# K's split parts stored woven in 32-byte runs for the score matmuls of a decoder layer

**Profile.** How to read it: one execution, slowest core, us unless ns; L and a number is a source line. 1 busy time by engine, 2 the same in 40 slices (tenths; PEclk the granted TensorE clock), 3 DMA queues, 4 the chain that set the end, 5 groups by cost and what they waited for, 6 DMA issues and landing times.

```text
span 223.9 us, 4345 instructions; the slowest of 8 cores (222.5 to 223.9 us)
## 1 busy us (share of the span) xinstructions
PE 215.5 (96%) x1114; PEld 181.2 (81%) x1114; DVE 142.9 (64%) x324; ACT 121.6 (54%) x275; POOL 137.7 (61%) x146
## 2 busy tenths in 40 slices
PE   7599999999999999999999999999999999998995
PEld 6389888888888888888888888888888888676884
DVE  2475776575757665757884747474747477468473
ACT  2345776464646565656475656575656555155110
POOL 2426576767686979696978686868697924010500
PEclk9999999999999999999999999999999999999999
DMA  5944405784918060605050506050501010000002
GB/s 130 285 147 142 143 1 97 206 202 165 258 46 247 36 190 0 187 0 192 1 189 3 188 1 188 1 192 1 187 13 37 1 49 0 0 0 3 1 4 94
DMA packets 7609, 21.42 MB, mean 96 GB/s; under 512 B 1632, under 2 KB 2016, under 8 KB 7456
## 3 DMA queue, kind: packets, MB, share of 16 engines
q1 hardware_dynamic: 7296, 21.13, 31.6%
q10 hardware_dynamic: 288, 0.00, 0.1%
HBM read 20.61 MB, written 0.52 MB: 94 GB/s over the span
## 4 chain that ended last, share of the span: by engine, by line
PE 89%; DMA 3%; DVE 2%; ACT 2%; issue 1%; SPq 0%; POOL 0%; DVEq 0%; ACTq 0%; POOLq 0%
PE score_ps L458 19%; PE q_ps L429 6%; PE q_ps L430 6%; PE k_ps L430 6%; PE k_ps L429 6%; PE q_ps L431 6%; PE k_ps L431 6%; PE out_ps L429 3%; PE out_ps L430 3%; PE out_ps L431 3%; PE vc_ps L431 3%; PE vc_ps L430 3%; PE vc_ps L429 3%; DMA w_raw<-in_w_first 3%; PE k_ps L452 1%
## 5 line engine op out<-in xcount | busy, mean ns | idle before, releaser
L353 POOL TENSOR_TENSOR w_sp<-w_raw,w_sp 128x512 fp32r<-128x512 f32 x47 | 62.9, 1342 | 9.3 <-ACT w_sp L709 6.1
L886 DVE TENSOR_REDUCE negm<-score_ps 128x1 f32<-128x512 f32 x63 | 43.1, 690 | 33.8 <-PE score_ps L458 33.7
L743 ACT ACTIVATE E<-score_ps,negm 128x512 f32<-128x512 f32 x63 | 43.3, 691 | 25.6 <-DVE negm L886 25.4
L458 PE MATMUL score_ps<-qk 128*128 128x512 f32 x189 | 48.4, 391 | 0.0
L458 PEld LDWEIGHTS score_ps<-qk 128*128 128x128 f32 x189 | 34.4, 188 | 6.7 <-issue 0.2
L709 ACT ACTIVATE w_sp<-w_raw 128x512 fp32r<-128x512 f32 x48 | 30.0, 625 | 5.9 <-DMA w_raw<-in_w_first 5.9
L905 DVE SCALAR_TENSOR_TENSOR acc<-E,rz,acc 128x256 f32<-128x256 f32 x45 | 26.2, 582 | 8.2 <-DVE rz L893 8.2
L350 POOL TENSOR_TENSOR acc_sp<-acc,ones 128x256 fp32r<-128x256 f32 x15 | 9.2, 614 | 28.4 <-DVE acc L905 28.4
L429 PE MATMUL q_ps<-xT,w_sp 128*128 128x512 f32 x60 | 23.5, 392 | 0.0
L430 PE MATMUL q_ps<-xT,w_sp 128*128 128x512 f32 x60 | 23.5, 392 | 0.0
L431 PE MATMUL q_ps<-xT,w_sp 128*128 128x512 f32 x60 | 23.3, 389 | 0.0
(11 more groups left out here) (212 smaller groups left out, 422.4 us busy)
## 6 DMA issues: line engine op xcount, KB each, us to landing
w_raw<-in_wqkv SPq DMA_DIRECT2D x15, 768.0 KB, 5.8
wo_raw<-in_wo SPq DMA_DIRECT2D x16, 256.0 KB, 3.5
x_rows<-in_x SPq DMA_DIRECT2D x4, 256.0 KB, 5.1
W_raw<-in_WT SPq DMA_DIRECT2D x1, 1024.0 KB, 8.1
w_raw<-in_w_first SPq DMA_DIRECT2D x3, 256.0 KB, 7.6
xaw_raw<-in_xaw SPq DMA_DIRECT2D x1, 640.0 KB, 6.6
BT_raw<-in_BT SPq DMA_DIRECT2D x1, 512.0 KB, 5.8
bias_b<-in_bias SPq DMA_DIRECT2D x1, 256.0 KB, 4.7
```

Source lines behind the costliest of these rows:

```text
L353: return nc.gpsimd.tensor_tensor(dst, src, hi.bitcast(fp32), ALU.subtract)
L458: return nc.tensor.matmul(score_bank(h, t)[:, :], qk[:, h % 2, 0, fq, t * P:(t + 1) * P], qk[:, h % 2, 1, fk, :], start=start, stop=stop)
L743: nc.scalar.activation(E[:, h % 2, t], score_bank(h, t)[:, :], ACT.Exp, bias=negm[:, h % 2, t:t + 1], accum_out=zsum[:, h % 2, t:t + 1])\
L886: nc.vector.tensor_reduce(negm[:, h % 2, t:t + 1], score_bank(h, t)[:, :], AX.X, ALU.max, negate=True).then_inc(max_ready, 1)
```

**Starting point.**

| | value |
|---|---|
| time, median of 3 | 225.4 us (224.93 to 252.92) |
| the profiled execution's own time | 225.54 us |
| its span, slowest core / all cores | 223.9 us / 222.5 to 223.9 us |
| granted TensorE clock, mean of each core | 0.999 to 1.0 |
| TensorE matmul busy | 215.5 us (96%), 1114 matmuls |
| TensorE weight load busy | 181.2 us (81%) |
| VectorE busy | 142.9 us (64%) |
| ScalarE busy | 121.6 us (54%) |
| GpSimd busy | 137.7 us (61%) |
| chain that ended last, by engine | TensorE 89%, DMA 3%, VectorE 2%, ScalarE 2% |

**Reference program.**

```python
def _L0_attn_ref(x, w_qkv, w_o):
    qkv = jnp.einsum('bsh,hf->bsf', x, w_qkv)           # then q, k, v per head
    ...
    scores = jnp.einsum('bhqd,bhkd->bhqk', q, k) / jnp.sqrt(jnp.float32(D_HEAD))
    probs = jax.nn.softmax(scores, axis=-1)
    values = jnp.einsum('bhqk,bhkd->bhkd', probs, v)
    ...
    return jnp.einsum('bsf,fh->bsh', values, w_o)

x = x + _L0_attn_ref(_layernorm(x), w_qkv, w_o)
x = x + _L0_xattn_ref(_layernorm(x), ctx_2048, mask_BxS2_bk0)   # 64 memory tokens
x = x + _L0_ffn_ref(_layernorm(x), W, bias, rw1, rb1, rw2, rb2, A, B, gates)  # top 2 of 16 low-rank experts
```

**Change tried.**

`qk` is replaced by `q_sp`, which holds Q's parts as before, and `k_woven`, which holds all four parts of K (two buffers by high and low). Each partition has 32 pairs of 288 bytes. In a pair, part i (i = 2 * buffer + high/low) has its first 8 floats at 32 * i bytes and its next 8 at 128 + 32 * i bytes; the last 32 bytes of the 288 are not used. One part is thus 64 runs of 32 bytes, at distances of 128 and 160 bytes in turn. The views `k_sp` and `in_runs` keep the order of the elements: the score matmul reads the keys in the same order from other addresses, and ScalarE and VectorE write (VectorE also reads) the parts in these runs. Stationary operands, the number and order of instructions and every semaphore are as they were.

```diff
-        qk = sb("qk", [P, 2, 2, 2, SQ], f32r)
+        q_sp = sb("q_sp", [P, 2, 2, SQ], f32r)
+        WEAVE_RUN, WEAVE_PAIRS = 8, SQ // 16
+        k_woven = sb("k_woven", [P, WEAVE_PAIRS, 9 * WEAVE_RUN], f32r)
...
+        def k_sp(par, f):
+            first = (2 * par + f) * WEAVE_RUN
+            pair = k_woven[:, :, first:first + 5 * WEAVE_RUN + 0]
+            return (pair.rearrange("p a (u e) -> p a u e", e=WEAVE_RUN))[:, :, 0:5:4, :]
+
+        def in_runs(ap):
+            return ap.rearrange("p (a u e) -> p a u e", u=2, e=WEAVE_RUN)
...
-                    return nc.tensor.matmul(score_bank(h, t)[:, :], qk[:, h % 2, 0, fq, t * P:(t + 1) * P],
-                                            qk[:, h % 2, 1, fk, :], start=start, stop=stop)
+                    return nc.tensor.matmul(score_bank(h, t)[:, :], q_sp[:, h % 2, fq, t * P:(t + 1) * P],
+                                            k_sp(h % 2, fk), start=start, stop=stop)
...
-                nc.scalar.activation(qk[:, h % 2, 0, HI], q_ps[:, :], ACT.Copy, scale=SCALE).then_inc(q_hi, 1)
+                nc.scalar.activation(q_sp[:, h % 2, HI], q_ps[:, :], ACT.Copy, scale=SCALE).then_inc(q_hi, 1)
...
-                nc.scalar.activation(qk[:, h % 2, 1, HI], k_ps[:, :], ACT.Copy).then_inc(k_hi, 1)
+                nc.scalar.activation(k_sp(h % 2, HI), in_runs(k_ps[:, :]), ACT.Copy).then_inc(k_hi, 1)
...
-                nc.vector.tensor_tensor(qk[:, h % 2, 1, LO], k_ps[:, :], qk[:, h % 2, 1, HI].bitcast(fp32),
+                nc.vector.tensor_tensor(k_sp(h % 2, LO), in_runs(k_ps[:, :]), k_sp(h % 2, HI).bitcast(fp32),
                                         ALU.subtract).then_inc(k_split, 1)
```

More of the change, by code:

```diff
@@ L752, in _ @@
             act.wait_ge(q_own_proj, 1)
-            nc.scalar.activation(qk[:, 0, 0, HI, own], q_own_ps[:, 0:OWN], ACT.Copy, scale=SCALE).then_inc(q_own_hi, 1)
+            nc.scalar.activation(q_sp[:, 0, HI, own], q_own_ps[:, 0:OWN], ACT.Copy, scale=SCALE).then_inc(q_own_hi, 1)
             x_high(2)
@@ L760, in _ @@
             act.wait_ge(q_proj, 1)
-            nc.scalar.activation(qk[:, 0, 0, HI, rest], q_rest_ps[:, 0:OWN], ACT.Copy, scale=SCALE).then_inc(q_hi, 1)
+            nc.scalar.activation(q_sp[:, 0, HI, rest], q_rest_ps[:, 0:OWN], ACT.Copy, scale=SCALE).then_inc(q_hi, 1)
             w_high(1, V)
@@ L874, in q_low @@
                 dve.wait_ge(q_hi, h + 1)
-                nc.vector.scalar_tensor_tensor(qk[:, h % 2, 0, LO], q_ps[:, :], SCALE,
-                                               qk[:, h % 2, 0, HI].bitcast(fp32), ALU.mult, ALU.subtract)\
+                nc.vector.scalar_tensor_tensor(q_sp[:, h % 2, LO], q_ps[:, :], SCALE,
+                                               q_sp[:, h % 2, HI].bitcast(fp32), ALU.mult, ALU.subtract)\
                     .then_inc(q_split, 1)
@@ L974, in _ @@
             dve.wait_ge(q_own_hi, 1)
-            nc.vector.scalar_tensor_tensor(qk[:, 0, 0, LO, own], q_own_ps[:, 0:OWN], SCALE,
-                                           qk[:, 0, 0, HI, own].bitcast(fp32), ALU.mult, ALU.subtract)\
+            nc.vector.scalar_tensor_tensor(q_sp[:, 0, LO, own], q_own_ps[:, 0:OWN], SCALE,
+                                           q_sp[:, 0, HI, own].bitcast(fp32), ALU.mult, ALU.subtract)\
                 .then_inc(q_own_split, 1)
@@ L981, in _ @@
             dve.wait_ge(q_hi, 1)
-            nc.vector.scalar_tensor_tensor(qk[:, 0, 0, LO, rest], q_rest_ps[:, 0:OWN], SCALE,
-                                           qk[:, 0, 0, HI, rest].bitcast(fp32), ALU.mult, ALU.subtract)\
+            nc.vector.scalar_tensor_tensor(q_sp[:, 0, LO, rest], q_rest_ps[:, 0:OWN], SCALE,
+                                           q_sp[:, 0, HI, rest].bitcast(fp32), ALU.mult, ALU.subtract)\
                 .then_inc(q_split, 1)
```

**Forecast.** The prediction took TensorE's matmul stream as the bound; 192 x 0 ns on TensorE plus nothing from the split's writes left the time unchanged at 225.4 us, range 224.4 to 228.6 us.

**After the run.** The edit cost 1.0% of the run time.

| | before | woven K |
|---|---|---|
| time, median (each 4 runs) | 225.73 us (224.93 to 252.92) | 227.80 us (227.46 to 227.98) |
| ratio to before, 95% interval | | 1.0102 (1.0066 to 1.0137) |
| span of the slowest core | 223.9 us | 225.8 us |
| TensorE matmul busy | 215.5 us | 218.7 us |
| granted clock, mean of each core | 0.999 to 1.0 | 0.999 to 1.0 |

The account below looks back on a forecast made before the run.

Parts of the forecast that it names:

- What bounds the kernel: Where the change acts, TensorE's matmul stream sets the time; score matmuls never idle before starting, 227 ns each.
- The writes have room: ScalarE's and VectorE's writes of K's parts end 1.7 and 1.3 us before their readers; taking twice as long delays nobody.
- 192 x 0 ns on TensorE: Each of 192 score matmuls costs nothing extra with woven reads; the 14 ns beyond streaming is a fixed instruction cost.
- The rival: Score matmuls lose one 0.42 ns cycle per run: 27 ns each, 5.1 us total, 230.5 us; chance 0.18 (over 2% slower).

**Why the forecast of no change was wrong.**

**What was measured, and its cause.** The kernel with woven K is slower by 1.0%, about 2.3 us (ratio 1.0102, interval 1.0066 to 1.0137). The cause is the score matmul itself. With its 512 moving columns read in the woven order, a score matmul starts its successor 242.0 ns after itself, with the contiguous order 229.8 ns; 192 of them make 2.3 us. With K written and read in contiguous floats again and every tensor left where the change had put it, the kernel took the time of the one before (ratio 1.001, 0.999 to 1.0031) and the matmul 229.4 ns. It is the read and not the writes: in series of 12 matmuls on an otherwise nearly idle core, on a buffer that nobody was writing, the woven order took 242 ns per matmul and the contiguous one 229.

**What bounds the kernel: right.** The forecast said that TensorE's stream of matmuls sets the time and that score matmuls never wait. So every nanosecond on them counts, and the cost per matmul times 192 gave the time in each kernel: 12.2 ns and 2.3 us for the woven order, 3.9 ns and 0.75 us with K in 64 runs of 32 bytes at a pitch of 64 bytes (measured 0.6 us between the medians, 1.1 us by the ratio), 3.9 ns less and 0.75 us less with the same runs at a pitch of 80 bytes (0.6 us less measured).

**The writes have room: right.** ScalarE and VectorE still take 0.60 and 0.69 us for K's parts when they write them in runs, and end 1.7 and 1.3 us ahead of their reader.

**"192 x 0 ns on TensorE": this is the step that failed.** From 227 ns for 512 columns, 213 of them streaming at 2.4 GHz (the granted clock was full before and after), the forecast took it that the other 14 ns were a fixed cost of the instruction that no order of reading changes. They aren't fixed: the term measured 192 x 12.2 ns. Put in series on a nearly idle core, matmuls of 512 columns lay 227 to 243 ns apart by the order of reading, and 226 ns on the mean in the kernel with a pitch of 80 bytes. That projections with another, also contiguous, operand had 227 ns too only showed what contiguous reads cost; it said nothing of another order. Even the contiguous reads of the kernel before didn't always cost 227 ns: six score matmuls behind matmuls of 512 columns took 1.36 us of its chain, six behind matmuls of 256 columns 1.39 us, with up to 236 ns for one. The Trainium skill has a rule that bears on this ("SBUF — State Buffer", section "Specifications (TRN2)": lines of 16 bytes, at least two hits in a line for full bandwidth, and a penalty for each crossing to a new line). By it, full runs of 32 bytes would read like contiguous floats, four hits in every line and as many crossings. This case's trace disagrees for the woven order (a mean duration of 405 against 391 ns), and there the measurement decides; at the pitch of 80 bytes (387 ns) the runs cost no more, as by the rule.

**The rival: right side, wrong mechanism.** The forecast's way to a slower kernel was one lost cycle for each of 64 runs, 27 ns per matmul and 230.5 us. The excess was 12 to 14 ns, and it isn't counted by runs. With K laid out in other ways in the kernel, and against the contiguous mean duration, 128 runs of 16 bytes cost 3 ns, 16 runs of 128 bytes 4 ns, and 64 runs of 32 bytes between 4 ns less and 11 ns more by their pitch. The range up to 228.6 us held the time, but neither the sum (no loss) nor the rival (5.1 us) gives a loss of 2.3 us; that it fell inside is luck.

**Left open.** What picks the cost. As its sole cause the runs rule out the number of runs, their length, the span, the third dimension and a power of two in the pitch, and for the woven order also other engines at work and the length of the weight load. What ran ahead has a part too: twelve matmuls on 2 runs of 1,024 bytes at a pitch of 4,608 bytes took 2.78 us in one set of series, going through 224 to 240 ns, and 2.72 us in another, behind other matmuls. That the means of 29 of 36 series lie within 2 ns of 227, 233 or 240 ns, which is 32, 48 and 64 cycles of 2.4 GHz over the 512 columns (worked out), and that the distances repeat from core to core within 1 or 2 ns, suggests a fixed schedule between the moving read and something else in TensorE's own path. One candidate is the weight load: with 32 stationary columns in place of 128 one pattern cost 7 ns more. None of this is shown.

**To carry to other kernels.**

In a kernel that TensorE bounds, a strided moving operand isn't free even when its runs are long and aligned: measure the very pattern before building a layout on it, since neither the number of runs nor their length told the cost here, and multiply the excess by the count on the chain. A series of a dozen back-to-back matmuls gave the cost in the kernel within 2 ns for the woven order and for one that cost nothing, but was 5 to 6 ns off for another (233 to 234 ns in series, 239 in the kernel), so the last word is the kernel's own. "The same time as the others" in a row of the kernel before shows only what is common to them, here that they all read contiguously. And look at the distance between starts, or at a chain piece divided by its count: the mean duration (391 ns) is 1.7 times what a matmul costs (227 to 230 ns).

**What the runs showed of the hardware.**

- In series at full clock, a matmul with 512 fp32r moving columns costs 227 ns in steady state when they are contiguous, and on the mean of the last eight of twelve between 227 and 243 ns when they are strided. With 64 runs of 32 bytes it was 227 (pitch 80), 229 (pitch 112), 233 (48, 64, 128), 240 (144) and 241 ns (pitch 96).
- The steady state takes a while to come, and what ran ahead decides how long. The contiguous series went through 235, 225, 230, 236, 229, 232 and 231 ns and had 226 to 228 ns from the eighth matmul on, on the cores alike. 2 runs of 1,024 bytes at a pitch of 4,608 bytes went through nearly the same values, behind four others, in one set of series and had 226 or 227 ns from the first on in another.
- Contiguous reading isn't the cheapest in the kernel. The first two score tiles of each head, behind 256-column matmuls, have distances of 233, 236, 228, 233, 231, 226 ns with contiguous K, and of 230, 227, 225, 222, 223, 226 ns with a pitch of 80 bytes. The kernel gained 0.27% (ratio 0.9973, 0.995 to 0.9996) from a layout with gaps.
- ScalarE's and VectorE's reads and writes of SBUF in runs of 32 bytes cost nothing: 597 and 691 ns woven, 600 and 692 ns contiguous.
